# A fused attention and expert block: quotients one step later and in place, projection between the first weighings, reciprocal on 128x128

### What is the reference?

```python
def _L0_attn_ref(x, Wq, Wkv_down, Wk_up, Wv_up, Wout):        # x: [32, 256, 128]
    q = einsum('bld,dhk->blhk', x, Wq)                          # 16 heads of 64
    latent = einsum('bld,dc->blc', x, Wkv_down)                 # 32 latent channels
    k = einsum('blc,chk->blhk', latent, Wk_up)
    v = einsum('blc,chk->blhk', latent, Wv_up)
    attn = einsum('bqhd,bkhd->bhqk', q, k) / sqrt(64)
    attn = softmax(where(causal_mask, attn, finfo.min), axis=-1)
    y = einsum('bhqk,bkhd->bqhd', attn, v)
    return einsum('bqhd,hdo->bqo', y, Wout)

def _L0_ffn_ref(x, gate_w, gate_b, rms_w, w1, b1, w2, b2):      # 8 experts, hidden 256, top 1
    logits = x @ gate_w.T + gate_b
    logits = logits * rsqrt(mean(logits**2) + eps) * rms_w
    g, idx = top_k(softmax(logits / 0.5), 1)
    norm_g = g / (g + 1e-06)
    h = gelu(einsum('nd,edh->neh', x, w1) + b1)
    y = einsum('neh,ehd->ned', h, w2) + b2
    return (y * norm_g).sum(axis=experts)

x = x + _L0_attn_ref(layernorm(x), ...)
x = x + _L0_ffn_ref(layernorm(x), ...)
return x
```

### Which lines change?

- The division is done in place, in one of two tiles O in turn, and at the end of GpSimd's step instead of between its second and third mask. Projection and residual of a batch follow two steps behind its weighing, instead of one; two of each fall into the first chunk of the feed-forward stage.
- In TensorE's step the projection moves from the fourth group, ahead of the maxima's transpose, to between the weighings of group 0 and group 1. The weighings of groups 1 and 2 then stand in the fourth group, both ahead of that transpose. All sums stay behind it: `sums` is called with an empty range ahead of it, and with all groups behind it.
- The sums of both query halves go to different rows of one 128x128 block (`one_t` is twice as large), so the reciprocal runs over 128x128 instead of 128x256 elements; the sums are more matmuls of 128 columns, and the spread is eight DMAs instead of four.
- On ScalarE the exponential of group 3 moves ahead of the copy of O's group 1. On VectorE the residual moves from behind the maxima of group 3 to behind those of group 2.

```diff
--- before.py
+++ after.py
@@ -82,8 +82,8 @@
         m_hi = sb("m_hi", [H * QT, P], F32R)
         m_lo = sb("m_lo", [H * QT, P], F32R)
         O = sb("O", [P, NG, L], F32)
-        On = sb("On", [P, NG, L], F32)
-        rden = sb("rden", [P, L], F32)
+        Os = [O, sb("O2", [P, NG, L], F32)]
+        rden = sb("rden", [P, P], F32)
         rdb = sb("rdb", [P, NG, L], F32)
         wq_sb = Pr[0][:, 0:H * HD]
         wk_sb = Pr[1][0:C, 0:H * HD]
@@ -99,7 +99,7 @@
         A_full = O[:, 0:H * C // L, :].rearrange("p t q -> p (t q)")
         Wvo = sb("Wvo", [P, NG, D], F32)
         mask = sb("mask", [P, L])
-        one_t = sb("one_t", [P, NG, C], F32)
+        one_t = sb("one_t", [P, 2 * NG, C], F32)
         neg_half = sb("neg_half", [P, SQ], F32)
 
         x_in = [sem(f"x_in{i}") for i in range(5)]
@@ -256,8 +256,12 @@
                 def spread_sums(b):
 
                     sp.wait_ge(rden_done, b + 1)
+                    if b:
+                        sp.wait_ge(on_done, b)
                     for t in range(NG):
-                        sp.dma_start(rdb[:, t, :], rden[t::NG, :].unsqueeze(1).to_broadcast([P // NG, NG, L])).then_inc(rdb_in, 16)
+                        for s in range(QT):
+                            sp.dma_start(rdb[:, t, s * P:s * P + P],
+                                         rden[NG * s + t::2 * NG, :].unsqueeze(1).to_broadcast([P // (2 * NG), 2 * NG, P])).then_inc(rdb_in, 16)
 
                 stack_q(0, 0, 0)
                 stack_q(1, 0, 1)
@@ -300,10 +304,10 @@
                 pool.affine_select(out=mask[:, :], in_=mask[:, :], compare_op=ALU.is_ge, fill=MASKED, base=P,
                                    pattern=[[-1, L]], channel_multiplier=1).then_inc(consts, 1)
 
-                pool.affine_select(out=one_t[:, :, :].rearrange("p t (w n) -> p t w n", n=NG),
-                                   in_=one_t[:, :, :].rearrange("p t (w n) -> p t w n", n=NG),
+                pool.affine_select(out=one_t[:, :, :].rearrange("p t (w n) -> p t w n", n=2 * NG),
+                                   in_=one_t[:, :, :].rearrange("p t (w n) -> p t w n", n=2 * NG),
                                    compare_op=ALU.not_equal, fill=1.0, base=0,
-                                   pattern=[[-1, NG], [0, C // NG], [1, NG]], channel_multiplier=0).then_inc(consts, 1)
+                                   pattern=[[-1, 2 * NG], [0, C // (2 * NG)], [1, 2 * NG]], channel_multiplier=0).then_inc(consts, 1)
                 def low_xT(b):
                     pool.wait_ge(xT_copied, b + 1)
                     pool.tensor_tensor(xT_lo[:, :], xnT[:, :], xT_hi[:, :].bitcast(F32), ALU.subtract).then_inc(xT_lo_done, 1)
@@ -333,10 +337,9 @@
 
                 def divide(b):
                     pool.wait_ge(o_copied, NG * b + NG)
-                    pool.wait_ge(rdb_in, 16 * NG * (b + 1))
-                    if later(b, 1):
-                        pool.wait_ge(out_ready, b)
-                    pool.tensor_tensor(On[:, :, :], O[:, :, :], rdb[:, :, :], ALU.mult).then_inc(on_done, 1)
+                    pool.wait_ge(rdb_in, 16 * QT * NG * (b + 1))
+                    o = Os[b % 2][:, :, :]
+                    pool.tensor_tensor(o, o, rdb[:, :, :], ALU.mult).then_inc(on_done, 1)
 
                 def rsqrt_var(c, u):
                     pool.wait_ge(var_done, c + 1)
@@ -357,12 +360,12 @@
                     mask_probs(i, 0, u)
                     sum_probs(i, 0, u)
                     mask_probs(i, 1, u)
-                    if later(i, 1):
-                        divide(i - 1)
                     mask_probs(i, 2, u)
                     sum_probs(i, 1, u)
                     sum_probs(i, 2, u)
                     mask_probs(i, 3, u)
+                    if i:
+                        divide(i - 1)
                     if isinstance(i, int) and i in (1, 2):
                         root(SQ * (i + 1), SQ, 4 * i + 3)
                 batches(pool, step)
@@ -430,9 +433,9 @@
 
                 def copy_o(b, t):
                     act.wait_ge(o_ready, NG * b + t + 1)
-                    if later(b, 1):
-                        act.wait_ge(on_done, b)
-                    act.activation(O[:, t, :], banks[int(t != 1)][:, 0:L], ACT.Copy).then_inc(o_copied, 1)
+                    if b >= 2:
+                        act.wait_ge(out_ready, b - 1)
+                    act.activation(Os[b % 2][:, t, :], banks[int(t != 1)][:, 0:L], ACT.Copy).then_inc(o_copied, 1)
 
                 def exps(b, t, u):
                     act.wait_ge(scoresT_ready, NG * b + t + 1)
@@ -479,8 +482,8 @@
                         high_queries(i + 2, turn(r, u, 1))
                     exps(i, 2, u)
                     copy_o(i, 0)
+                    exps(i, 3, u)
                     copy_o(i, 1)
-                    exps(i, 3, u)
                     if not ahead:
 
                         act.activation(gelu_of_zero[:, :], zero_col[:, :], ACT.Gelu)
@@ -579,8 +582,8 @@
                 def invert_sums(b):
                     dve.wait_ge(d_ready, b + 1)
                     if later(b, 1):
-                        dve.wait_ge(rdb_in, 16 * NG * b)
-                    dve.reciprocal(rden[:, :], banks[0][:, 0:L]).then_inc(rden_done, 1)
+                        dve.wait_ge(rdb_in, 16 * QT * NG * b)
+                    dve.reciprocal(rden[:, :], banks[0][:, 0:P]).then_inc(rden_done, 1)
 
                 def residual(b):
                     dve.wait_ge(out_ready, b + 1)
@@ -740,6 +743,8 @@
                             low_queries(i + 2, turn(r, u, 1))
                         if t == 1 and ahead == 1:
                             small_weights()
+                        if t == 2 and i >= 2:
+                            residual(i - 2)
                         if t == 2 and ahead == 2:
                             chunk_stats(0, 0)
                         if t == 2 and ahead == 1:
@@ -751,8 +756,6 @@
                             low_weights(0)
                         if t == 3 and not ahead:
                             low_weights(1)
-                    if later(i, 1):
-                        residual(i - 1)
                     if ahead:
                         split_max(i + 1, *turn(r, u, 1))
                     if ahead >= 3:
@@ -777,7 +780,9 @@
                             normalize_chunk(c + 1, 1 - u)
                         if k == 3 and not after(c, 1):
                             gate_max(0)
-                        if k == 7 and not after(c, 1):
+                        if k == 5 and not after(c, 1):
+                            residual(B - 2)
+                        if k == 9 and not after(c, 1):
                             residual(B - 1)
                         if k == 10:
                             gate_out(c, u)
@@ -899,27 +904,30 @@
                                         skip_group_check=True)
                     ins.then_inc(o_ready, 1)
 
-                def sums(b, u, bank):
-                    for t in range(NG):
+                def sums(b, u, bank, groups):
+                    for t in groups:
                         if t < NG - 1:
                             pe.wait_ge(summed, (NG - 1) * b + t + 1)
                             blocks = Pr[(NG * u + t) % PR][:, :].rearrange("p (n q) -> p n q", q=P)
-                            for j in range(G):
-                                last = 3 * G + j
-                                pe.matmul(bank[C * j:C * j + C, 0:L], one_t[:, t, :], blocks[:, 2 * j:last + 1:last - 2 * j, :],
-                                          start=(t == 0), stop=False, skip_group_check=True)
+                            for s in range(QT):
+                                for j in range(G):
+                                    pe.matmul(bank[C * j:C * j + C, 0:P], one_t[:, NG * s + t, :],
+                                              blocks[:, 3 * G + j if s else 2 * j, :],
+                                              start=(t == 0 and s == 0), stop=False, skip_group_check=True)
                         else:
                             pe.wait_ge(masked, NG * b + t + 1)
-                            for s, j, p, q in parts(u, t):
-                                ins = pe.matmul(bank[C * j:C * j + C, q], one_t[:, t, :], p, start=False, stop=(s == 1),
-                                                skip_group_check=True)
+                            blocks = Pr[(NG * u + t) % PR][:, :].rearrange("p (n q) -> p n q", q=P)
+                            for s, of in ((0, lambda j: 2 * j), (1, lambda j: 2 * j + 1), (1, lambda j: 2 * G + j)):
+                                for j in range(G):
+                                    ins = pe.matmul(bank[C * j:C * j + C, 0:P], one_t[:, NG * s + t, :], blocks[:, of(j), :],
+                                                    start=False, stop=(of(j) >= 2 * G), skip_group_check=True)
                             ins.then_inc(d_ready, 1)
 
                 def project(b, bank):
                     pe.wait_ge(on_done, b + 1)
```

(31 more changed lines are left out.)

### What does the profiler show before the change?

How to read it: one execution, slowest core, us unless ns; L and a number is a source line. 1 busy time by engine, 2 the same in 40 slices (tenths; PEclk the granted TensorE clock), 3 DMA queues, 4 the chain that set the end, 5 groups by cost and what they waited for, 6 DMA issues and landing times. The chain is left out here.

```text
span 1007.7 us, 24007 instructions
## 1 busy us (share of the span) xinstructions
PE 952.0 (94%) x7822; PEld 768.0 (76%) x7822; DVE 814.6 (81%) x3274; ACT 641.4 (64%) x989; POOL 521.8 (52%) x483
## 2 busy tenths in 40 slices
PE   5489999999999999999999977999999999999997
PEld 4468787878777777878787755888888888888886
DVE  4789998999989898989899865677777777777775
ACT  3036464555555454646455455888888888888886
POOL 2138766675757576767667566433333333333330
PEclk9579999999999999999999988999999999999999
DMA  9624545464555445454645400000000000000000
GB/s 273 156 66 122 137 111 144 109 146 112 128 129 125 123 122 128 119 134 114 144 108 133 121 26 22 0 12 22 10 10 10 10 10 10 10 10 10 10 12 21
DMA packets 55207, 81.28 MB, mean 81 GB/s; under 512 B 9828, under 2 KB 40580, under 8 KB 55108
## 3 DMA queue, kind: packets, MB, share of 16 engines
q1 hardware_dynamic: 51892, 78.96, 31.1%
q10 hardware_dynamic: 3216, 1.07, 0.4%
HBM read 7.64 MB, written 4.19 MB: 12 GB/s over the span
## 5 line engine op out<-in xcount | busy, mean ns | idle before, releaser
L566 DVE CUSTOM_DVE_ANT_0 scores_q<-scores_q,mask 128x128 f32<-128x128 f32 x1008 | 323.3, 393 | 2.9 <-PE scores_q L869 1.4
L658 DVE TENSOR_TENSOR Qstack<-probs,Qstack 128x512 fp32r<-128x512 f32 x256 | 176.8, 691 | 90.5 <-ACT probs L504 89.2
L964 PE MATMUL bank<-Qstack 128*128 128x512 f32 x768 | 217.9, 392 | 4.8 <-DVE Qstack L658 4.6
L445 ACT ACTIVATE probs<-scores_k 128x1536 f32<-128x1536 f32 x126 | 182.9, 1452 | 55.4 <-PE scores_k L884 54.5
L322 POOL TENSOR_SCALAR_AFFINE_SELECT probs<-probs 128x512 f32<-128x512 f32 x256 | 158.9, 644 | 50.2 <-ACT probs L445 49.9
L964 PEld LDWEIGHTS bank<-Qstack 128*128 128x128 f32 x768 | 142.7, 188 | 39.9 <-issue 8.1
L502 ACT ACTIVATE Qstack<-scores_q,b_col 128x512 fp32r<-128x512 f32 x192 | 132.3, 689 | 43.8 <-PE scores_q L957 29.5
L435 ACT ACTIVATE O<-bank 128x256 f32<-128x256 f32 x128 | 45.8, 382 | 162.9 <-PE bank L898 129.8
L566 DVE DVE_READ_ACCUMULATOR2_ANT qmax<- 128x1 f32 x1024 | 143.1, 140 | 0.7
L504 ACT ACTIVATE probs<-scores_q,b_col 128x512 f32<-128x512 f32 x192 | 130.7, 681 | 0.0
L957 PE MATMUL scores_q<-q_hi,Qstack 128*128 128x512 f32 x384 | 122.9, 401 | 0.0
(11 more groups left out here) (157 smaller groups left out, 1699.7 us busy)
## 6 DMA issues: line engine op xcount, KB each, us to landing
Qstack<-q_hi SPq DMA_DIRECT2D x256, 128.0 KB, 2.3
Qstack<-q_lo SPq DMA_DIRECT2D x128, 128.0 KB, 2.4
rdb<-rden SPq DMA_DIRECT2D x128, 128.0 KB, 2.1
out<-probs SPq DMA_DIRECT2D x16, 256.0 KB, 2.3
w_raw<-in_L_ffn_w SPq DMA_DIRECT2D x1, 1024.0 KB, 11.0
X<-in_L_attn_x_bld SPq DMA_DIRECT2D x1, 768.0 KB, 6.7
probs<-in_L_attn_Wq SPq DMA_DIRECT2D x1, 512.0 KB, 4.4
probs<-in_L_attn_Wout SPq DMA_DIRECT2D x1, 512.0 KB, 8.0
```

What stands on the lines that cost most here:

```text
L445: act.activation(Pr[(NG * u + t) % PR][:, 0:PG], bank[:, :, :].rearrange("p a q -> p (a q)"), ACT.Exp).then_inc(exp_done, 1)
L566: ins = dve.tensor_tensor_reduce(part, part, late, 1.0, MASKED, ALU.add, ALU.max, qmax[:, G * t + j, min(a_, 1):min(a_, 1) + 1])
L658: dve.tensor_tensor(h_lo[k % NH], hid[k % NH], h_hi[k % NH].bitcast(F32), ALU.subtract).then_inc(hlo_done, 1)
L964: ins = pe.matmul(sum_banks[u][:, :], ws[:, k, :], hs[k % NH], start=(k == 0 and m == 0), stop=(k == HC - 1 and m == 2))
```

### What were the times without the change?

| | |
|---|---|
| median of 3 runs | 1009.17 us (1008.88 to 1011.4) |
| the profiled execution | 1009.43 us, span 1007.7 us |
| granted TensorE clock, mean | 0.976 |
| PE (TensorE matmul) busy | 952.0 us (94%) |
| DVE (VectorE) busy | 814.6 us (81%) |
| ACT (ScalarE) busy | 641.4 us (64%) |
| POOL (GpSimd) busy | 521.8 us (52%) |

### What did the forecast say?

The prediction took a loop between TensorE and VectorE to set the attention step. It netted its terms to about -0.8 us a step, -23 us over some 29 full steps, giving 987 us, range 973 to 1002.

### Did it help?

The kernel now needs 2.5% more time.

The changed kernel takes 1036.4 us (median of 4 runs, 1030.18 to 1040.75) where the kernel before takes 1010.28 us on the same chip: a ratio of 1.0247, 95% interval 1.0222 to 1.0273. It is slower.

A forecast was written before the change was run, and what follows sets the result against it.

The forecast's parts named there:

- a step of slack: Attention step: the division on GpSimd and the doubled number of small spreads have a step of slack; no cost charged.
- The gain from the weighing ahead of the transpose: TensorE, attention step: the weighing from 276.31 to 276.99 moves ahead of the maxima's transpose, -0.68 us a step.
- The gain from the reciprocal: VectorE, attention step: the reciprocal over half the columns takes about half of 1.76 us, -0.85 us a step.
- The residual and the projection: Attention step: residual among the maxima, +0.35 us; 1.95 us projection before the fourth group's scores, mostly slack, +0.1 us.
- The wait on the low queries and latents: VectorE, attention step: arriving earlier, it waits longer for ScalarE's high queries and on the latents, +0.4 us.
- The sums' 72 records: TensorE, attention step: sums become 72 records of 128 columns instead of 40; short ones seem cheap, charged +0.1 us.
- The prediction's strongest way to the slower side: Attention step: projection before the scores starves VectorE by 1.2 us, ScalarE's exponential adds 0.5 us; about 1015 us, slower 0.07.

### Why was the prediction wrong?

The prediction was 987 us (973 to 1002) and faster; the kernel takes 1036.4 us against 1010.3 us.

The main cause of the measured outcome: the attention step is set by a loop in which VectorE and TensorE wait for each other in turn, and the change moved the projection (TensorE) and the residual (VectorE) from places where they cost nothing to places ahead of the last maxima, in that loop. The way from the low queries to the maxima's transpose grew from 6.41 to 7.09 us a step. Between two kernels that share the short reciprocal, the old place of the division and the old place of the weighing, and differ in this new order, the time went from 1012.4 to 1028.2 us: 15.8 of the 26 us. What was to pay for it did not: the two gains, forecast at 0.85 and 0.68 us a step, took 0.06 us and nothing off the mean step. Built up part by part (each row holds the parts of the rows above it too; the kernel before took 1012.3 us beside the fourth kernel and 1010.3 us beside the others, so the ratios are what to compare; the steps are in us, from the profiled executions):

| kernel | time | ratio to the kernel before | quiet step | mean step |
|---|---|---|---|---|
| before | 1010.3 us | 1 | 17.16 | 17.22 |
| reciprocal on 128x128, eight spreads | 1012.4 us | 1.0020 | 16.89 | 17.16 |
| projection and residual at their new places, two steps behind the weighing; division in place; ScalarE's copy behind the exponential | 1028.2 us | 1.0172 | 17.55 | 17.64 |
| weighing of group 2 ahead of the transpose | 1031.6 us | 1.0201 | 16.90 | 17.75 |
| division at the end of GpSimd's step (the changed kernel) | 1036.4 us | 1.0247 | 17.48 | 17.87 |

The second cause is a collision: at its new place GpSimd's division runs beside VectorE's normalizing and holds it up. That made the way from the transpose to the next reciprocal 3.54 us where it is 2.44 us without the collision and was 3.08 us before. In a quiet step it takes away what the weighing had given, but in time it is the smaller part: about 5 us in the last row (the intervals of the two ratios, 1.0178 to 1.0224 and 1.0222 to 1.0273, just touch), 2 us where the weighing stands behind the transpose (1030.3 against 1028.2 us). The price of a part depends on what is there already. In the changed kernel's profile (span 1028.3 against 1007.7 us) the steady steps are 9.3 us of the loss, the first four steps, where the collision is joined by a fall of the clock, 8.0 us, and the tail 4.0 us. Why taking the collision away does not win the time back (1031.6 us) is a third limit, the DMA of the maxima, below.

- **GpSimd's division was moved beside VectorE's normalizing, and the prediction said it had a step of slack.** It looked only at when the division's result is needed, not at what runs beside it. The pair of normalizing instructions, SBUF to SBUF, took 2.79 us instead of 1.04 us, and the way from the maxima's transpose to the next reciprocal 3.54 us. With the division alone put back between the masks the pair took 0.58 us and the way 2.44 us. With the division left at its new place but cut into four instructions the pair took 1.58 us and the way again 2.44 us. So the long instruction holds VectorE up, not GpSimd's work as such. This is also told by the Trainium skill (SBUF — State Buffer, Who interferes with whom): a `tensor_scalar` of VectorE that runs in a 2-port mode shares a port pair with GpSimd, and the later of two such instructions waits until the earlier is through. By that rule the trace agrees: the pair ends 0.3 us behind the division, and the maxima and low queries, which read PSUM, kept their length (0.47 and 0.69 us) in the kernel before, where the division ran beside them. That VectorE runs these two in such a mode no run here shows.
- **The gain from the weighing ahead of the transpose, -0.68 us, holds only without that collision, and only in quiet steps.** With the division put back between the masks the way behind the transpose is 2.44 us instead of 3.08 us (-0.64). In the changed kernel it is +0.46 us, as 2.79 us of normalizing fill it. In time the weighing's new place gained nothing: 1028.2 us without it, 1031.6 us with it.
- **The gain from the reciprocal, -0.85 us, was right for the instruction (1.76 to 0.94 us) and wrong for the step.** With this part alone in the kernel before the step fell by only 0.27 us: VectorE then waits 0.4 us for scores that TensorE makes behind the last weighing. The time did not fall at all (1012.4 us, ratio 1.0020, 1.0006 to 1.0033).
- **The residual and the projection, charged with 0.35 and 0.1 us, were under-sized, and their new order is the largest part of the loss.** From the low queries to the transpose the step grew by 0.68 us (6.41 to 7.09), in every kernel with the whole new order. With three quarters of the projection left out it was 6.79 us: 0.3 us is the long projection in front of the scores, charged with 0.1. The other 0.4 us is put down to the residual, an instruction of 0.42 us, charged about rightly; it was not moved back by itself. The prediction took most of the projection's extra length to fall into slack. Most did, but 0.3 us did not. At the old places neither cost anything: the projection ended as VectorE had the last maximum (276.05 us, the transpose began at 276.10), and the residual lay behind the maxima, where VectorE waited 1.2 us for the sums. With the new order and the weighing behind the transpose TensorE waits 0.96 us for the maxima and VectorE then 1.68 us for the sums.
- **The wait on the low queries and latents, +0.4 us, did not come in quiet steps**: latents to low queries are 2.36 us before and 2.37 us after. In other steps a little of it came: with the changed kernel the median of this stretch is 2.47 us.
- **The sums' 72 records, +0.1 us, cost nothing to speak of**: 1.99 us from the first sum to the last weighing (516.91 to 518.90), 1.94 us before (276.99 to 278.93).
- **The sum itself was added up wrongly.** -0.68 - 0.85 + 0.35 + 0.1 + 0.1 + 0.4 is -0.58 us, not -0.8: by its own terms the prediction should have read 992 us. It still would have been on the wrong side.
- **What the sum lacked altogether: the maxima's DMA.** The maxima reach the scores by key through a DMA. TensorE used to arrive 5.1 us after the transpose. Without the weighing and the long reciprocal in between, and without the collision, it arrives after 4.2 us, and the DMA lands at times later. With the division put back between the masks TensorE waited 10.3 us for it between 130 and 560 us, and behind a wait of 1.36 us its clock was at 1.2 instead of 2.4 GHz for nearly 7 us: that step took 21.4 us where quiet ones take 16.9, and the mean was 17.75. The time was still 1031.6 us. With the weighing also put back behind the transpose these waits fell to 1.6 us, the mean step was 17.64 us, and the time 1028.2 us. So the two repairs do not add up: less work behind the transpose gives short steps that the DMA breaks up, more work gives even steps of 17.55 us.
- **The first four steps** took 76.8 us against 68.8. VectorE has statistics to make there as well, behind the 2.6 us of normalizing; TensorE waited 1.62 us for the reciprocal, and its granted clock was 0.92 and 0.84 in the second and third step against 1.00 before. All three kernels with an undivided division at the end of GpSimd's step have slow first steps (73.7 to 76.8 us), those with it between the masks do not except for single disturbed steps (68.5 to 71.3 us). The kernel with the division in four instructions is in between at 73.0 us, with one step of 19.9 us and two of 18.1 us.
- **The tail**: the first chunk of the feed-forward stage now holds two projections of 1.95 us. The second is new there, and a wait of 3.17 us on the low hidden values (2.86 us before) was followed by matmuls at 1.62 us for three that otherwise take 0.93 us. The rest of the 4.0 us is not taken apart.

What stays open: the projection and the residual were not put back by themselves, so their 15.8 us are not parted between them, and no run shows what the changed kernel would take without them. Of the 15.3 us between the profiled spans of these two kernels 11.8 us are steady steps; 4.1 us lie in the last four attention steps and are not taken apart. The other three executions of the changed kernel took 5 to 11 us more than the profiled one, and have no trace; by the profiles, waits and clock falls are the part of the step that varies, but that is inferred. A kernel that keeps the short way behind the transpose and has the maxima's rows earlier was not tried, so it is not shown that it would be faster than the one before.

The prediction's strongest way to the slower side named the projection in front of the scores (1.2 us a step) and ScalarE's exponential (0.5 us a step), for about 1015 us. The first was the right place to look, though it costs 0.3 us directly and the residual beside it 0.4 us; ScalarE's copy held the transpose back for 0.5 us in all between 130 and 560 us. The collision and the maxima's DMA it did not name.

### What carries over to other kernels?

Before moving work, find out whether it stands where its engine would wait in any case; a move into the loop that sets the step costs its length again in every step. And look at what the neighbouring engines run at its new place, not only at when its result is due: in this case a long GpSimd instruction beside a short SBUF-to-SBUF one of VectorE cost the short one the rest of the long one's time, and less when it was cut up. When two engines wait for each other in turn, a shorter instruction is worth only what its successor can use: follow the loop once round with the new length, down to the transfers whose cover is the very work that is taken away. And add the terms up again.

### What did the runs show of the hardware?

- The pair of 128x128 normalizing instructions takes 0.58 us alone, 1.04 us beside the end of a 0.6 us mask, 1.58 us beside a division in four instructions, and 2.79 us beside one of 2.42 us. VectorE thus got its turn between two of the four instructions that GpSimd issued back to back.
- It also goes the other way. With the division between the masks and the weighing behind the transpose, in the last attention step GpSimd's division ran beside VectorE's low weights (two SBUF operands) and took nearly twice its 2.38 us:

```profile
618.62 4.48 POOL L342 TENSOR_TENSOR O<-O,rdb 128x1024 f32<-128x1024 f32 x1
```

- Matmuls of a 128x32 stationary block on 128 columns cost 28 ns each (48 in 1.34 us), on 256 columns 54 ns (24 in 1.29 us): twice the records at half the width cost 0.05 us here.
- The 16 KB DMAs of the maxima's rows took 2.1 to 4.2 us to land, with a median of 2.9 us, in the kernel with the division back between the masks, and 2.1 to 3.9 us, median 2.6 us, in the kernel before. TensorE waited for them in 14 steps of the one and in 3 of the other between 130 and 560 us; its scores by key could begin as early as 4.1 us after the transpose in the one and 5.1 us in the other.
